# ScalarE copies the head of a transposed block after the second Exp of the unit before, in a graph attention block on one core

**Trace summary.** One profiled execution on the slowest core, in us unless ns is written; L12 is line 12 of the kernel. 1 busy time (PEld: TensorE's weight loads), 2 busy tenths in 40 slices (PEclk: granted clock), 3 DMA queues, 4 the chain that ended last, 5 costly groups with the idle time before them and its releaser, 6 DMA issues.

```text
span 1870.5 us, 44861 instructions
## 1 busy us (share of the span) xinstructions
PE 1828.4 (98%) x19584; PEld 1450.2 (78%) x19584; DVE 1247.7 (67%) x1546; ACT 1279.2 (68%) x1209; POOL 1270.9 (68%) x793
## 2 busy tenths in 40 slices
PE   4999999999999999999999999999998999999999
PEld 3777777777777777777777777777777888888888
DVE  7998888789988778778777877777776211011111
ACT  5999998888888989889989899899885000000000
POOL 5889999889999999999999999999871000000000
PEclk9999999999999999999999999999999999999999
DMA  9966877779977888877777888887436745545520
GB/s 154 185 91 91 125 114 91 95 99 113 117 101 99 100 107 101 109 98 103 92 102 94 100 105 102 100 109 97 116 119 246 242 151 172 197 169 188 196 102 12
DMA packets 190409, 229.39 MB, mean 123 GB/s; under 512 B 7940, under 2 KB 163588, under 8 KB 186116
## 3 DMA queue, kind: packets, MB, share of 16 engines
q0 software_dynamic: 135168, 67.13, 45.9%
q1 hardware_dynamic: 29380, 145.77, 21.5%
q10 hardware_dynamic: 25664, 13.63, 2.6%
HBM read 352.32 MB, written 75.50 MB: 229 GB/s over the span
## 4 chain that ended last, share of the span: by engine, by line
PE 89%; POOL 5%; DVE 2%; issue 2%; ACT 1%; DMA 0%; SPq 0%; DVEq 0%; POOLq 0%; ACTq 0%
PE cos_ps L838 32%; PE cos_ps L918 12%; PE top_ps L918 12%; PE top_ps L884 11%; PE top_ps L888 11%; PE top_ps L886 11%; POOL ustage L331 4%; DVE xe L710 1%; POOL arena L310 1%; PE cos_ps L895 0%; DMA asb<-x_in 0%; ACT asb L373 0%; DVE uT_lo L622 0%; DVE small L496 0%; ACT xe L435 0%
## 5 line engine op out<-in xcount | busy, mean ns | idle before, releaser
L331 POOL TENSOR_TENSOR ustage<-xe,ustage 128x1024 f16<-128x1024 f32 x512 | 1096.2, 2145 | 129.5 <-ACT xe L435 121.4
L710 DVE TENSOR_TENSOR xe<-cos_ps,arena 128x1024 f32<-128x1024 f32 x512 | 626.5, 1224 | 232.6 <-PE cos_ps L838 143.5
L428 ACT ACTIVATE ustage<-xe,ebias,ab 128x1024 f16<-128x1024 f32 x512 | 635.2, 1241 | 131.8 <-DVE xe L710 130.3
L884 PE MATMUL top_ps<-h,ustage 128*128 128x129 f16 x4096 | 719.1, 220 | 5.8 <-POOL ustage L331 3.6
L888 PE MATMUL top_ps<-h,ustage 128*128 128x129 f16 x4096 | 718.9, 220 | 0.0
L886 PE MATMUL top_ps<-hlo,ustage 128*128 128x128 f16 x4096 | 718.4, 219 | 0.0
L435 ACT ACTIVATE xe<-xe,ebias,ab 128x1024 f32<-128x1024 f32 x512 | 628.7, 1228 | 0.7 <-POOL ustage L331 0.5
L884 PEld LDWEIGHTS top_ps<-h,ustage 128*128 128x128 f16 x4096 | 400.9, 98 | 65.8 <-POOL ustage L331 10.1
L886 PEld LDWEIGHTS top_ps<-hlo,ustage 128*128 128x128 f16 x4096 | 400.8, 98 | 56.6
L888 PEld LDWEIGHTS top_ps<-h,ustage 128*128 128x128 f16 x4096 | 400.8, 98 | 0.0
L838 PE MATMUL cos_ps<-uT_hi 128*128 128x512 f16 x1024 | 305.8, 380 | 7.6 <-DVE uT_lo L622 6.3
(11 more groups left out here) (114 smaller groups left out, 1029.3 us busy)
## 6 DMA issues: line engine op xcount, KB each, us to landing
arena<-adj_in_dram POOLq DMA_DIRECT2D x256, 256.0 KB, 7.9
at_scratch<-arena SPq DMA_DIRECT2D x128, 512.0 KB, 5.0
arena<-at_scratch SPq DMA_DIRECT2D x26, 2048.0 KB, 8.7
xe<-at_scratch SPq DMA_DIRECT2D x6, 2048.0 KB, 8.9
h_scratch<-asb SPq DMA_DIRECT2D x16, 256.0 KB, 11.0
arena<-h_scratch SPq DMA_DIRECT2D x16, 256.0 KB, 6.5
ustage<-h_scratch ACTq DMA_DIRECT2D x8, 512.0 KB, 4.1
ptmp<-x_in ACTq DMA_DIRECT2D x8, 512.0 KB, 5.4
```

The lines of the kernel that those rows point to most:

```text
L331: nc.gpsimd.tensor_tensor(elo[:, n % ES, :], ef[:, n % XS, :], ehi[:, n % ES, :], ALU.subtract).then_inc(elo_done, 1)
L428: nc.scalar.activation(ehi[:, n % ES, :], xm[:, n % XS, :], ACT.Exp, bias=ebias[:, 0:1], scale=ab[:, 1:2]).then_inc(ehi_done, 1)
L710: nc.vector.tensor_tensor(xm[:, n % XS, :], cos_ps[:, slot_of(n), :], at8[:, m % W, :, n % B], ALU.mult).then_inc(x_done, 1)
L884: nc.tensor.matmul(top_ps[:, bank, col:col + P + 1], head, h1[:, s, 0:P + 1], start=(first and t % 3 == 0), stop=final, skip_group_check=True)
```

**Old kernel.**

- time, median of 3 runs: 1872.66 us (1872.62 to 1873.98)
- the profiled execution's own time: 1872.62 us
- its span: 1870.5 us
- TensorE matmul busy (PE): 1828.4 us, 98%
- VectorE busy (DVE): 1247.7 us, 67%
- ScalarE busy (ACT): 1279.2 us, 68%
- GpSimd busy (POOL): 1270.9 us, 68%
- mean granted TensorE clock: 0.998
- chain of waits, share by engine: PE 89%, POOL 5%, DVE 2%, issue 2%, ACT 1%

**Computes.**

```python
def reference(x, adj, t, alpha, beta):                      # x 8192 x 128, adj 8192 x 8192 of 0 and 1
    h = jnp.maximum(_layernorm(x, axis=-1), 0.0)
    deg = jnp.clip(adj.sum(axis=1), 1.0)
    dis = deg ** (-0.5)
    adj_norm = dis[:, None] * adj * dis[None, :]
    diffusion = adj_norm @ h - h
    norms = jnp.maximum(jnp.linalg.norm(h, axis=-1), COS_EPS)
    sim = h @ h.T / (norms[:, None] * norms[None, :])
    attn = jax.nn.softmax(beta * sim * adj, axis=1)
    return x + diffusion + jax.nn.sigmoid(alpha) * (attn @ h - h)
```

**Patch.** At each of the six units n in AHEAD, ScalarE's copy of the head stood between the first and the second Exp of unit n - 1. It now stands behind the second Exp of unit n - 1 and ahead of the first Exp of unit n. The number of instructions, their sizes and the waits of each are as before.

```diff
@@ -422,14 +422,13 @@
                 run = RUN_OF[(n - LAG) // 16] if n >= LAG else 0
                 if n >= 16 and n - LAG + 1 == 16 * RUNS[run][2] and run not in ADDED:
                     copy_acc(run)
+                if n in AHEAD:
+                    copy_head(AHEAD[n], (slot_of(n) + 1) % 2)
                 act.wait_ge(x_done, n + 1)
                 if n >= ES:
                     act.wait_ge(attn_done, n - ES + 1)
                 nc.scalar.activation(ehi[:, n % ES, :], xm[:, n % XS, :], ACT.Exp, bias=ebias[:, 0:1],
                                      scale=ab[:, 1:2]).then_inc(ehi_done, 1)
-
-                if n + 1 in AHEAD:
-                    copy_head(AHEAD[n + 1], (slot_of(n + 1) + 1) % 2)
                 if n >= XS:
                     act.wait_ge(elo_done, n - XS + 1)
                 nc.scalar.activation(ef[:, n % XS, :], xm[:, n % XS, :], ACT.Exp, bias=ebias[:, 0:1],
```

**Predicted.** The prediction took TensorE to bound the kernel. Six delays of 1.13 us make 6.8 us, less about 0.3 us: 1872.7 + 6.5 = 1879.2 us, with 1876.0 to 1881.5 us for 8 in 10.

**Effect.** New time over old: 1.0058, so slower.

The changed kernel took 1883.75 us (median of 5, 1882.02 to 1885.18) against 1872.66 us before (5 runs, 1871.1 to 1873.98). The ratio is 1.0058, 95% interval 1.0044 to 1.0074: slower by about 11 us. The profiled execution of the changed kernel took 1885.31 us with a span of 1883.2 us, 12.7 us more than the 1870.5 us before.

A forecast was written before the change was run, and what follows sets the result against it.

The forecast's parts named there:

- TensorE bounds the kernel and an added wait is not recovered: In the unit loop: TensorE's matmuls are busy for 98% of the span, so a wait added there is lost.
- The copy comes 1.13 us later at each of the six units: On ScalarE, where a new uT block is made: copy, tail and next cosines each move about 1.13 us, 6.8 us in all.
- Less 0.3 us for rest slack and earlier remainders: Taken off the 6.8 us of delay at the six units: about 0.3 us, leaving 6.5 us.
- GpSimd's earlier remainder: Behind the second Exp, which comes 0.90 us earlier: GpSimd's remainder comes sooner too, giving TensorE next to nothing.
- the sum: Over the six units: 6.8 us less about 0.3 us, so 1872.7 + 6.5 = 1879.2 us, 0.35% slower.
- The other ways that I had named: Two cases at the six units with at most 1 us per event: about 1873 us, no change; chance of same 0.12.
- TensorE's three-unit lead in the sums: At the six units: this lead hides most of the later tail; about 1873 us, no change; chance of same 0.12.
- Earlier remainders: Behind each of the six events: GpSimd's sooner results shorten waits; about 1873 us, no change; chance of same 0.12.

**Why the prediction was right on the wait and missed the clock.**

The change makes the kernel slower by 11 us, 1872.7 to 1883.8 us (ratio 1.0058). The main cause is that ScalarE's copy of the head of uT comes later, behind an Exp, on a chain without slack: the head of a new block (its fp16 copy), the tail (what the head leaves of it, made by VectorE), TensorE's next matmuls for the cosines. TensorE's matmuls waited 9.9 us for that tail in place of 2.2, and TensorE, which bounds the kernel, has no place to win 7.7 us back. The rest goes with TensorE's clock, which is often at half for a while after the longer waits: of the 12.7 us between the two profiled executions 7.7 are wait, and about 5 go with three stretches at half clock. I forecast 1879.2 us, 0.35% slower, in a range of 1876.0 to 1881.5 us, which the time missed.

- **"TensorE bounds the kernel and an added wait is not recovered": right.** With the copy moved at four of the six units, TensorE waited 5.1 us more, and the kernel took 5.2 us more (ratio 1.0028); its profiled execution was at full clock from 60 us on. In traces without a clock fall the stretch from unit 23's cosines to the second series of matmuls grew by the added waits alone, 6.4 us for 6.6. And among executions with the same mean granted clock, 0.999, moving the copy at two, four and six units cost 2.6, 5.4 and 7.6 us, where the waits grew by 2.8, 5.1 and 7.7 us.

- **"The copy comes 1.13 us later at each of the six units": right at four, short at two.** At units 22, 78, 98 and 106 the wait of VectorE grew by 1.13 us. At units 30 and 66 it grew by 1.52 and 1.53 us (0.99 to 2.51, 2.18 to 3.71), since a Relu of 0.48 us, 0.39 to the next start, follows the second Exp there, and the moved copy went behind both. The forecast read one unit's timeline and multiplied by six.

- **"Less 0.3 us for rest slack and earlier remainders": not borne out, and small.** The waits grew by 7.7 us, not 6.5. With 7.7 us the sum would have been 1880.4 us, still inside the range. GpSimd's earlier remainder gave TensorE nothing: its wait for GpSimd was 3.6 us before and 3.7 after.

- **The step that failed: the sum had no term for TensorE's clock.** I counted the wait as idle time only. In the profiled execution of the changed kernel the granted clock was at half (1.2 GHz) right behind a wait of 2.44 us, and from 1.2 us behind the end of one of 1.99 us. Two executions with the same waits at the six units, one with both falls and one with neither, differ by 3.40 us over the same stretch, 1329.52 and 1326.12 us, so a fall costs 1.7 us. The falls hang on the idling: with useless matmuls put into the six waits of the changed kernel, and no other change, the tail came as late as without them (VectorE still waited 15.3 us for the head), the clock stayed full in the trace from 60 us on, and the kernel took 1880.96 us; with the wait ahead of the second series of matmuls filled as well, 1879.76 us (ratio 1.0033, 1.0020 to 1.0045), close to 1872.7 + 7.7 = 1880.4 us. One trace at full clock proves little, as the same waits without filler had one too; the times do more. With both places filled all five executions took 1879.0 to 1880.24 us; with the six waits left empty, ten of eleven took 1882.02 us or more. The Trainium skill, page "TensorE: Matmul & The Clock Gate", Part 1, describes the gate as having just these two levels, half and full, and half as the state after idling; these traces agree (0.50 and 1.00), with the fall showing once matmuls had resumed.

- **The other ways that I had named did not come true.** TensorE's three-unit lead in the sums hid nothing, as the waits grew by the whole delay: in program order the cosines of the next unit stand ahead of the sums that it could have done. Earlier remainders shortened no wait, as said above.

**What stays open.** Waits of the same length bring a fall in some executions and not in others. With the copy moved at units 66 and 78 alone, the profiled execution (1878.48 us) had both falls, but the median of 11 was 1875.61 us, which fits the wait without them. With the copy moved at all six, all executions lay at or above 1882.02 us, and with filler ahead of the second series alone four of five did. Why falls are that much likelier then was not found. The same page and part of the Trainium skill says that the monitor's windows run free of the kernel, so that the point of a change varies from run to run; a shift of the loop against them would fit, but no run here shows those windows. With the wait ahead of the second series filled in both orders the distance is 1883.66 - 1871.47 = 12.2 us, of which the waits are 7.7 and two falls 3.4. The last 1 us has the size of another stretch at half clock, early in the program: between 34 and 42 us the clock is at half for about 6.8 us in some traces of either order and for 3.4 us in others, and the longer one goes with some 1.2 us more. The mean clock of these executions (0.996 at 1883.66 us, 0.999 at 1871.47 us) fits that, but they have no trace that shows it. The third fall, at the start of the second series, sits in a wait of 2.85 us that the order does not touch; it cost 1.69 us in the profiled execution of the changed kernel and 1.4 us in that with the copy moved at two units. That the kernel before has it in some executions as well is likely and not shown: 7 of its 33 executions with a known clock have a mean of 0.997, and none of the 11 with that wait filled, but no trace of it has the fall.

**What to carry to other kernels.**

An engine's small job that feeds a chain without slack should stand ahead of its bulk work for other units, even if the bulk work is delayed by it: here 0.9 us of earlier Exp was worth nothing, and 1.13 us of later copy cost 1.13 us of waiting. Check every place that an edit of a loop touches, not one and a factor: what else the program puts there (the Relu) is part of the delay. And where TensorE bounds the kernel and a change lets it wait some 2 us, put a second term beside the wait, for a clock at half after it, here 1.7 us in some executions and nothing in others.

**What the runs showed of the hardware.**

TensorE's granted clock fell from full to half after waits of 2.44, 1.99 and 2.85 us (1.4 to 1.7 us lost for each), in other executions not after waits of the same length, and in no trace here behind the waits of up to 1.67 us at the other uT units. It showed up to 1.2 us after the matmuls had resumed. All eight traces have half clock between 34 and 42 us too, for about 3.4 or 6.8 us, whatever the order of the copy. The mean granted clock of an execution, 0.999 to 0.995, went down with the number of such stretches in the eight traces, and it sorts the times of one kernel. Matmuls with no purpose in such a wait, up to 18 of 252 columns (2.10 us), kept the clock at full from 60 us on in both traces and made the changed kernel 3 to 4 us shorter by the medians, 1883.75 to 1880.96 and 1879.76 us. In the kernel before, 22 of them in a wait of 2.84 us brought the executions to between 1871.04 and 1872.66 us, where without them they lay between 1871.03 and 1874.26 us; its ratio, 0.9985 to 1.0002, does not exclude no change of the mean.
